# Absorbed query products of an attention layer, made of upper and lower float32r parts

## The diff under test

The folded weights leave PSUM as float32r `a1_hi`, `a2_hi` (both by ScalarE now), and VectorE subtracts each from the PSUM value into `a1_lo`, `a2_lo`; `a_1` and `a_2` are gone. The query latents are split too, `cq_hi` by ScalarE and `cq_lo` by GpSimd. Each group of absorbed products is upper x upper + upper x lower + lower x upper, twelve float32r matmuls in place of four float32 ones. The rotary products stay float32. The spread copy `csb` of the SiLU vector is gone: the gate's products read `csil` with a stride of zero. Turned queries 1 go to PSUM bank 2 in place of 3, and one wait of TensorE is dropped. The lower parts lie in the space of `v2`, which is written later. In the diff, declarations of semaphores and renamings are left out.

```diff
@@ -92,7 +92,7 @@
         wqp1, wqp2 = sb("wqp1", [P, NH * ROPE]), sb("wqp2", [P, BANK])
-        a_1, a_2 = sb("a_1", [P, NH * KVL]), sb("a_2", [P, BANK])
+        a1_hi, a2_hi = sb("a1_hi", [P, NH * KVL], F32R), sb("a2_hi", [P, BANK], F32R)
         b_row = sb("b_row", [P, CIN])
...
@@ -153,7 +153,11 @@
         s_last = [t[:, W3:W3 + 4 * P].rearrange("p (n k) -> p n k", n=4) for t in (x_t, x_tok)]
+        v2_at = next_place()
         v2 = sb("v2", [P, NP, HID])
+        a1_lo, a2_lo, cq_hi, cq_lo = (nc.alloc_sbuf_tensor_at(n, shape, F32R, offset=v2_at + at * 4) for n, shape, at in (
+            ("a1_lo", [P, NH * KVL], 0), ("a2_lo", [P, BANK], NH * KVL), ("cq_hi", [P, 2, P], NH * KVL + BANK),
+            ("cq_lo", [P, 2, P], NH * KVL + BANK + 2 * P)))
         rden = sb("rden", [P, NP, 2])
...
@@ -220,7 +224,7 @@
         H2_BANKS, LG_BANK = (1, 6), 7
-        QT_BANKS = (7, 3)
+        QT_BANKS = (7, 2, 7, 3)
         T_BANKS = (6, 7)
...
@@ -318,8 +322,10 @@
                 act.wait_ge(a_mm, g + 1)
-                act.activation(a_1[:].rearrange("p (b c) -> p b c", b=2)[:, :, g * P * 2:(g + 1) * P * 2],
+                act.activation(a1_hi[:].rearrange("p (b c) -> p b c", b=2)[:, :, g * P * 2:(g + 1) * P * 2],
                                ps[:, A1_BANK:A1_BANK + 2, g * P * 2:(g + 1) * P * 2], ACT.Copy).then_inc(a1_done, 1)
+                cols = slice(g * 2 * P, (g + 1) * 2 * P)
+                act.activation(a2_hi[:, cols], ps[:, A2_BANK, cols], ACT.Copy).then_inc(a2_done, 1)
...
@@ -334,8 +340,8 @@
             act.wait_ge(cqt_mm, 1)
-            act.activation(cq_t1[:], ps[:, CQT_BANK, 0:P], ACT.Copy, scale=q_s[:, 0:1]).then_inc(cqt_done, 1)
-            act.activation(cq_t2[:], ps[:, CQT_BANK, P:2 * P], ACT.Copy, scale=q_s[:, 1:2]).then_inc(cqt_done, 1)
+            act.activation(cq_t[:, 0, :], ps[:, CQT_BANK, 0:P], ACT.Copy, scale=q_s[:, 0:1]).then_inc(cqt_done, 1)
+            act.activation(cq_t[:, 1, :], ps[:, CQT_BANK, P:2 * P], ACT.Copy, scale=q_s[:, 1:2]).then_inc(cqt_done, 1)
             act.wait_ge(cq_done, 2)
...
@@ -380,6 +386,8 @@
             take_a1(0)
+            act.wait_ge(cqt_done, 2)
+            act.activation(cq_hi[:], cq_t[:], ACT.Copy).then_inc(cqhi_done, 1)
             take_keys()
...
@@ -529,10 +537,17 @@
-            def take_a2(g):
-                dve.wait_ge(a_mm, g + 1)
+            def lower_a1(g):
                 cols = slice(g * 2 * P, (g + 1) * 2 * P)
-                dve.tensor_copy(a_2[:, cols], ps[:, A2_BANK, cols]).then_inc(a2_done, 1)
+                dve.wait_ge(a1_done, g + 1)
+                hi, lo = (t[:].rearrange("p (b c) -> p b c", b=2)[:, :, cols] for t in (a1_hi, a1_lo))
+                dve.tensor_tensor(lo, ps[:, A1_BANK:A1_BANK + 2, cols], hi.bitcast(F32), ALU.subtract).then_inc(alo_done, 1)
+
+            def lower_a2(g):
+                cols = slice(g * 2 * P, (g + 1) * 2 * P)
+                dve.wait_ge(a2_done, g + 1)
+                dve.tensor_tensor(a2_lo[:, cols], ps[:, A2_BANK, cols], a2_hi[:, cols].bitcast(F32),
+                                  ALU.subtract).then_inc(alo_done, 1)
...
@@ -608,17 +623,17 @@
             key_tokens(1)
             key_squares(0)
             key_squares(1)
-            take_a2(0)
+            lower_a1(0)
             key_latents(0)
             key_latents(1)
+            lower_a2(0)
             dve.wait_ge(ld["rope"], 16)
             rotary_keys(0)
             rotary_keys(1)
             rotary_products(0)
             rotary_products(1)
-            take_a2(1)
-            dve.wait_ge(csil_done, 1)
-            dve.tensor_copy(csb[:], csil[:].unsqueeze(2).to_broadcast([P, KH, P])).then_inc(csb_done, 1)
+            lower_a1(1)
+            lower_a2(1)
             c, n = half(rope_c, 1), half(rope_n, 1)
             dve.wait_ge(qrot_done, 4)
...
@@ -834,6 +849,8 @@
             latent_factor(1)
+            pool.wait_ge(cqhi_done, 1)
+            pool.tensor_tensor(cq_lo[:], cq_t[:], cq_hi[:].bitcast(F32), ALU.subtract).then_inc(cqlo_done, 1)
             pool.wait_ge(ld["rope"], 16)
...
@@ -923,7 +940,7 @@
                 for k in range(KH):
-                    mm = pe.matmul(ps[:, bank, 0:wmod.shape[2]], csb[:, k, :], wmod[:, k, :], start=(k == 0),
+                    mm = pe.matmul(ps[:, bank, 0:wmod.shape[2]], csil[:, k:k + 1].to_broadcast([P, P]), wmod[:, k, :], start=(k == 0),
                                    stop=(k == KH - 1))
...
@@ -997,14 +1014,12 @@
-            def products(w1, w2, banks, first, width):
+            def rotary_products():
                 for odd in range(2):
-                    at = odd * BANK + first
-                    pe.matmul(ps[:, banks[odd], 0:width], cq_t1[:], w1[:, at:at + width], start=True, stop=False)
+                    pe.matmul(ps[:, ROT_BANKS[odd], :], cq_t[:, 0, :], wqp1[:, odd * BANK:(odd + 1) * BANK], start=True, stop=False)
                 for odd in range(2):
                     rows = slice(QL2 * odd, QL2 * (odd + 1))
-                    pe.matmul(ps[:, banks[odd], 0:width], cq_t2[rows, :], w2[rows, first:first + width], start=False,
-                              stop=True).then_inc(qp_mm, 1)
+                    pe.matmul(ps[:, ROT_BANKS[odd], :], cq_t[rows, 1, :], wqp2[rows, :], start=False, stop=True).then_inc(qp_mm, 1)
...
@@ -1013,7 +1028,21 @@
                     pe.wait_ge(qabs_done, 2)
-                products(a_1, a_2, ABS_BANKS[g], 4 * KVL * g, 4 * KVL)
+                pe.wait_ge(alo_done, 2 * g + 2)
+                pe.wait_ge(cqhi_done, 1)
+                pe.wait_ge(cqlo_done, 1)
+                width, first = 4 * KVL, 4 * KVL * g
+                for i, (c, a) in enumerate(((cq_hi, a1_hi), (cq_hi, a1_lo), (cq_lo, a1_hi))):
+                    for odd in range(2):
+                        at = odd * BANK + first
+                        pe.matmul(ps[:, ABS_BANKS[g][odd], 0:width], c[:, 0, :], a[:, at:at + width], start=(i == 0), stop=False)
+                for i, (c, a) in enumerate(((cq_hi, a2_hi), (cq_hi, a2_lo), (cq_lo, a2_hi))):
+                    for odd in range(2):
+                        rows = slice(QL2 * odd, QL2 * (odd + 1))
+                        mm = pe.matmul(ps[:, ABS_BANKS[g][odd], 0:width], c[rows, 1, :], a[rows, first:first + width],
+                                       start=False, stop=(i == 2))
+                        if i == 2:
+                            mm.then_inc(qp_mm, 1)
...
@@ -1033,7 +1062,7 @@
             pe.wait_ge(ld["wqp"], 48)
-            products(wqp1, wqp2, ROT_BANKS, 0, BANK)
+            rotary_products()
...
@@ -1068,12 +1097,12 @@
                 for i in range(4):
-                    mm = pe.transpose(ps[:, QT_BANKS[j % 2], i * P:(i + 1) * P], q_tok[:, 4 * j + i, :], ident)
+                    mm = pe.transpose(ps[:, QT_BANKS[j], i * P:(i + 1) * P], q_tok[:, 4 * j + i, :], ident)
                 mm.then_inc(qt_mm, 1)
...
                 pe.wait_ge(ld["mod_ga"], 16)
-                pe.wait_ge(csb_done, 1)
+                pe.wait_ge(csil_done, 1)
                 modulation(GA_BANK, wmod_b[:, :, 0:HID]).then_inc(ga_mm, 1)
...
@@ -1086,7 +1115,6 @@
             turn_queries(0)
-            pe.wait_ge(a1_done, 2)
             turn_queries(1)
...
```

More of the change, by code:

```diff
@@ L120, in build @@
         table_s = sb("table_s", [P, 1])
-        csil, csb = sb("csil", [P, KH]), sb("csb", [P, KH, P])
+        csil = sb("csil", [P, KH])
         w_c = w_c_all[:].rearrange("p (k n) -> p k n", k=KH)
@@ L129, in build @@
         q_s = sb("q_s", [P, 2])
-        cq, cq_t1, cq_t2 = sb("cq", [P, 2 * P]), sb("cq_t1", [P, P]), sb("cq_t2", [P, P])
+        cq, cq_t = sb("cq", [P, 2 * P]), sb("cq_t", [P, 2, P])
         ssq, ms, rms = sb("ssq", [P, NT + 1]), sb("ms", [P, NT + 1]), sb("rms", [P, NT + 1])
@@ L174, in build @@
         ld_exp = [sem(f"ld_exp{e}") for e in range(E)]
-        (stored, set_done, csil_done, csb_done, mod_mm, mod_done, cab_done, sab_done, mean_mm, bias_mm, wc_done,
+        (stored, set_done, csil_done, mod_mm, mod_done, cab_done, sab_done, mean_mm, bias_mm, wc_done,
          brow_done) = (sem(n) for n in (
-             "stored", "set_done", "csil_done", "csb_done", "mod_mm", "mod_done", "cab_done", "sab_done", "mean_mm",
+             "stored", "set_done", "csil_done", "mod_mm", "mod_done", "cab_done", "sab_done", "mean_mm",
              "bias_mm", "wc_done", "brow_done"))
@@ L186, in build @@
             "krot_done", "kpe_done", "kv_done", "kt_mm", "kt_act", "kt_dve", "ve_done"))
-        a_mm, a1_done, a2_done, qp_mm, qrot_done, qpe_done, qabs_done, qt_mm, qt_act, qt_dve, qpart_done, qe_done = (
-            sem(n) for n in ("a_mm", "a1_done", "a2_done", "qp_mm", "qrot_done", "qpe_done", "qabs_done", "qt_mm",
+        a_mm, a1_done, a2_done, alo_done, cqhi_done, cqlo_done, qp_mm, qrot_done, qpe_done, qabs_done, qt_mm, qt_act, qt_dve, qpart_done, qe_done = (
```

(5 more changed lines are left out.)

## The computation

```python
h = _layernorm(x) * (1 + ca) + sa                      # x: 1024 tokens of 256, adaLN
q = rmsnorm(h @ wq_a.T, q_a_ln_w) @ wq_b.T             # 192 query latents; 16 heads of 128 + 64
q_nope, q_pe = (q[..., :NOPE], q[..., NOPE:])
ckv = h @ wkv_a.T
kv = rmsnorm(ckv[..., :KV_LORA], kv_a_ln_w)            # 64 key/value latents
w = wkv_b.reshape(NH, NOPE + VH, KV_LORA)
q_absorb = w[:, :NOPE, :]
out_absorb = w[:, VH:, :]
q_abs = jnp.einsum('bhsd,hdc->bhsc', q_nope, q_absorb)
scores = (einsum('bhsc,btc->bhst', q_abs, kv) + einsum('bhsd,bxtd->bhst', q_pe, k_pe)) * SCALE
# causal softmax, attention over kv, out_absorb, wo, gated residual;
# then adaLN, a router that takes 2 of 8 experts, their gated MLPs, gated residual
```

## The kernel as it stood

| what | us |
|---|---|
| time, median of 3 runs | 110.0 (109.44 to 110.69) |
| the profiled execution's own time | 109.62 |
| its span, slowest core (others from 105.3) | 107.8 |
| PE busy | 101.6 (94%) |
| VectorE busy | 73.2 (68%) |
| ScalarE busy | 66.1 (61%) |
| GpSimd busy | 61.1 (57%) |
| from 22 to 30 us: PE / VectorE / ScalarE / GpSimd busy | 8.00 / 7.24 / 2.45 / 6.07 |
| from 30 to 34 us: PE / VectorE / ScalarE / GpSimd busy | 4.00 / 2.97 / 3.83 / 0.38 |

### Its profile

One profiled execution on the slowest core, in us unless ns is written; L12 is line 12 of the kernel. 1 busy time (PEld: TensorE's weight loads), 2 busy tenths in 40 slices (PEclk: granted clock), 3 DMA queues, 4 the chain that ended last, 5 costly groups with the idle time before them and its releaser, 6 DMA issues.

```text
span 107.8 us, 2460 instructions; the slowest of 8 cores (105.3 to 107.8 us)
## 1 busy us (share of the span) xinstructions
PE 101.6 (94%) x890; PEld 85.3 (79%) x890; DVE 73.2 (68%) x218; ACT 66.1 (61%) x169; POOL 61.1 (57%) x56
## 2 busy tenths in 40 slices
PE   6999999589999999999999999999999999999890
PEld 6988789535977968786978899989879788898690
DVE  0015698779896797699889978787965575630661
ACT  3105386602598469598997979898777731421920
POOL 0000227594920099995392066759698757999940
PEclk9999999999999999999999999999999999999999
DMA  1899999999999999996100000000000000000001
GB/s 32 226 222 320 328 271 285 323 337 338 355 302 334 346 342 343 365 334 267 66 0 6 0 0 6 0 3 0 6 0 0 0 0 3 3 6 0 0 0 49
DMA packets 4316, 15.69 MB, mean 145 GB/s; under 512 B 592, under 2 KB 1360, under 8 KB 4048
## 3 DMA queue, kind: packets, MB, share of 16 engines
q1 hardware_dynamic: 4016, 15.44, 44.0%
q10 hardware_dynamic: 288, 0.10, 0.5%
HBM read 15.40 MB, written 0.13 MB: 144 GB/s over the span
## 4 chain that ended last, share of the span: by engine, by line
PE 75%; DMA 13%; SPq 6%; ACT 1%; issue 1%; DVE 0%; DVEq 0%; ACTq 0%
DMA wqp<-in_wqp 13%; PE ps L1279 11%; PE ps L1103 7%; PE ps L1176 6%; PE ps L1301 6%; PE ps L1170 5%; PE ps L1136 4%; PE ps L1121 4%; PE ps L1059 4%; PE ps L1003 3%; PE ps L1202 3%; PE ps L1146 3%; PE ps L1006 2%; PE ps L1192 2%; PE ps L1288 2%; PE ps L926 2%
## 5 line engine op out<-in xcount | busy, mean ns | idle before, releaser
L885 POOL TENSOR_TENSOR lo_first<-w_first,w_hi 128x1536 fp32r<-128x1536 f32 x4 | 13.8, 3456 | 10.6 <-ACT w_hi L423 10.6
L807 POOL TENSOR_TENSOR rstd<-var_e,half_neg 128x4 f32<-128x4 f32 (+1 forms) x3 | 2.6, 869 | 15.4 <-DVE var_e L545 15.4
L402 ACT ACTIVATE probs<-ps,neg_use 128x128 f32<-128x128 f32 x32 | 9.1, 370 | 1.1 <-DVE neg_use L662 1.0
L781 DVE TENSOR_TENSOR act_lo<-ps,act_hi 128x256 fp32r<-128x256 f32 x8 | 3.4, 424 | 8.1 <-ACT act_hi L498 7.9
L932 PE MATMUL ps<-warm_mat 128*128 128x128 f32 x38 | 7.7, 384 | 1.0 <-DVE k_tok L515 1.0
L932 PEld LDWEIGHTS ps<-warm_mat 128*128 128x128 f32 x38 | 7.4, 296 | 1.1 <-DVE k_tok L515 1.0
L1176 PE MATMUL ps<-k_tok,probs_t 128*64 128x65 f32 x192 | 7.4, 226 | 0.0
L1170 PEld LDWEIGHTS ps<-v_either,probs_t 128*128 128x128 f32 x48 | 6.4, 190 | 1.2 <-issue 0.7
L1176 PEld LDWEIGHTS ps<-k_tok,probs_t 128*64 128x64 f32 x192 | 6.2, 137 | 1.0
L1170 PE MATMUL ps<-v_either,probs_t 128*128 128x130 f32 x48 | 6.8, 277 | 0.1
L498 ACT ACTIVATE act_hi<-ps 128x256 fp32r<-128x256 f32 x8 | 3.0, 380 | 6.2 <-PE ps L1288 6.2
(11 more groups left out here) (222 smaller groups left out, 301.8 us busy)
## 6 DMA issues: line engine op xcount, KB each, us to landing
w_first<-in_w_exp SPq DMA_DIRECT2D x4, 768.0 KB, 21.7
wo<-in_wo SPq DMA_DIRECT2D x2, 1024.0 KB, 19.7
wqn<-in_wqn SPq DMA_DIRECT2D x2, 768.0 KB, 14.8
wqn<-in_w_exp SPq DMA_DIRECT2D x2, 768.0 KB, 24.6
x_tok<-in_xk SPq DMA_DIRECT2D x2, 512.0 KB, 10.1
wmod_b<-in_wmod_b SPq DMA_DIRECT2D x1, 768.0 KB, 22.2
x_t<-in_w_exp SPq DMA_DIRECT2D x1, 768.0 KB, 25.0
x_tok<-in_w_exp SPq DMA_DIRECT2D x1, 768.0 KB, 27.3
```

Of the source, the lines that this page charges most:

```text
L402: act.activation(probs[:, p % 2, u * P:(u + 1) * P], sx(p % 2)[:, u * P:(u + 1) * P], ACT.Exp, bias=bias[:, u:u + 1]).then_inc(exp_x, 1)
L885: return pool.tensor_tensor(w_parts[e][1][:, ks, parts], w_exp[e][:, ks, parts], w_parts[e][0][:, ks, parts].bitcast(F32), ALU.subtract)
```

## On the chip

Slower: a run takes 0.75% more time than it did.

The changed kernel took 110.56 us (median of 6 runs, 110.36 to 112.75) against 109.65 us (109.30 to 110.69) of the kernel before beside it: ratio 1.0075, 95% interval 1.004 to 1.011, so 0.8 us slower, clear of noise and inside 1%. The ratio leaves out the one run of 112.75 us, in which a core had a lower granted clock (0.985) than the others. The profiled execution took 110.36 us, its span is 108.6 us on the slowest core.

A forecast was written before the change was run, and what follows sets the result against it. TensorE was taken to bound the stage where the change acts, without idle time until about 84 us. The sum was 110.0 - 0.4 (shorter products) + 0.1 (new waits) = 109.7 us, range 108.9 to 110.7.

The forecast's parts named there:

- no idle time from the landing of the rotary weights: TensorE, from the rotary weights' landing at 21.83 us until about 84 us: never idle, so a microsecond it saves reaches the end.
- the forecast's sum: Whole kernel: 110.0 us, less 0.4 for shorter absorbed products, plus 0.1 for new waits, makes 109.7 us.
- A group of products was to fall from 1.50 to 1.2 to 1.4 us: TensorE's absorbed products: twelve float32r matmuls take 1.2 to 1.4 us a group, a gain of 0.2 to 0.5 for both.
- GpSimd's subtraction, priced at 0.74 us: GpSimd, off the path: one added subtraction of 0.74 us, most of it falling in a wait.
- VectorE was to end its rotary products 0.5 us later: VectorE, off the path: two subtractions, 0.67 + 0.42 us, replace each 0.42 us copy; rotary products end some 0.5 us later.
- New waits of 0 to 0.3 us: An allowance of 0 to 0.3 us for new waits, entered in the sum as 0.1 us.
- The way to end slower that was named: VectorE and GpSimd nearly full: turned keys, turned queries, second products each wait 0.5 us, giving 111.1 us; slower by over 1% 0.15.

## Review

### Why the prediction was wrong

The prediction was 109.7 us, a little faster, in 108.9 to 110.7. The kernel became 0.8 us slower (ratio 1.0075, interval 1.004 to 1.011); the time of 110.56 us lies in the range, the direction was missed.

The main cause of the measured outcome is GpSimd's one new subtraction, the lower part of the query latents, 0.73 us long. It stands where GpSimd and VectorE share the rotary keys, and it delays VectorE's rotary products, GpSimd's rotary sums and TensorE's turned queries by 0.67 us, counted from the last key projection. With that subtraction alone left out, VectorE's rotary products started at 8.53 us instead of 9.20 (8.52 before the change) and the kernel took 109.54 us, ratio 1.0019 to before. With VectorE's two first subtractions left out instead, which are 1.10 us of work, they still started at 9.13 us and the ratio was 1.0061.

Point by point:

- TensorE was taken to have no idle time from the landing of the rotary weights, so that a microsecond it saves reaches the end. This is the step that failed. It was read from the slowest core alone, where the rotary weights landed late and TensorE waited 1.48 us for them. On six of the eight cores TensorE waited 0.36 to 0.79 us for the rotary keys before the change. In the kernel before, the changed one and six variants of it, the queries were turned 3.07 to 3.08 us after VectorE's rotary products started (medians), whatever TensorE had to do in between. So VectorE and GpSimd set the pace up to the turned queries, and TensorE's saving in the first group was worth nothing: with no subtraction at all the queries were turned at 11.61 us, against 11.60 before. Where the weights landed late, TensorE did set the pace and the change still lost: on the core of each profile where that wait was longest (1.48 us before, 1.56 after) the stretch to the first scores of the last keys took 17.27 and 17.82 us; there the second group waited for VectorE's lower parts. In the terms of the forecast's sum, 0.1 us of new waits came out as 0.98, and the gain of 0.4 as 0.23.
- A group of products was to fall from 1.50 to 1.2 to 1.4 us, a gain of 0.2 to 0.5 us for both (these prices make it 0.2 to 0.6). This step was right: counted as the 1.50 us was, from the end of the work ahead to its own end, a group took 1.26 to 1.30 us after the change, on one core 0.73 us for the six matmuls on 128 rows and 0.55 for the six on 64, where 0.71 and 0.51 were priced. The gain is 0.24 us a group, and only the second group's counts: without any subtraction the whole stretch was 0.24 us shorter, the most that this change could bring in this order of work.
- GpSimd's subtraction, priced at 0.74 us, was to fall mostly into a wait. The size was right (0.73), the wait was not there. GpSimd's waits before the change lie ahead of the latents' factors (1.33 us) and behind the rotary keys (1.61 us), and the subtraction stands between them: GpSimd went from the latents' factors to the rotary keys without a pause, except for 0.16 us on the slowest core and 0.18 us on another, where it waited for the rotary table. And its cost wasn't its place in GpSimd's program alone. Beside it VectorE's instruction for the key latents took 0.94 us; beside a fill of 0.52 us put in the subtraction's place, which reads nothing from SBUF, it took 0.43. Moved behind GpSimd's first rotary keys, the subtraction held another VectorE instruction (0.70 us against 0.43), and the rotary products were as late (9.13 us). The Trainium skill, page "SBUF — State Buffer", section "Who interferes with whom", says that a VectorE instruction with two SBUF inputs contends with a GpSimd instruction that reads SBUF and not with one that only writes it; by that rule 0.94 and 0.43 us are what should be seen, and the traces agree.
- VectorE was to end its rotary products 0.5 us later because of its own subtractions (their prices, 0.67 + 0.42 us in place of a copy of 0.42, make 0.67). They were 0.68 us later, but not for that reason, so the nearness of the two sizes is luck. Its subtractions read PSUM and one SBUF tile, GpSimd's rotary instructions went on beside them, and the two engines' shared work finished almost as early: with the first two left out the rotary products started only 0.07 us earlier. They cost more, 0.32 us of the stretch, only where GpSimd's subtraction was gone, because there they alone held up the turned keys.
- New waits of 0 to 0.3 us were allowed. There were 0.67 us ahead of the turned queries, and about 0.3 us in the second group of products: from the turned queries to the gate took 2.49 us before, 2.26 with no subtractions, 2.57 in the changed kernel. So the delay in the second group is 0.31 us against what the shorter products alone would give. The sum is 0.67 - 0.23 + 0.31 = 0.75 us, as the stretch shows.
- The way to end slower that was named, waits for turned keys, turned queries and second products, has the right three places. The forecast priced three independent waits of 0.5 us (111.1 us); the first two are one delay of 0.67, met once.

### What to carry to other kernels

Where VectorE and GpSimd halve a job whose instructions read two SBUF tiles, count the two engines as one queue: 0.73 us added to GpSimd that reads SBUF delayed the shared work by 0.60 and 0.67 us in the two places where it was put. Work added to VectorE with two SBUF inputs was not tried. Work for VectorE that reads PSUM and one SBUF tile lets GpSimd go on, and 1.10 us of it cost 0.09 to 0.32 us here where 0.73 us of GpSimd's cost 0.47 to 0.70. And before a saving on the busiest engine is counted, look at the stretch on every core, with times from a common event: the slowest core of one execution may be slow for a reason that hides the usual wait.

### What the runs showed of the hardware

- VectorE's held latents instruction ended the same step after GpSimd's in both kernels: 0.27 us after the subtraction in the changed one (23.67 against 23.40), and 0.28 us after the rotary product in the kernel before (21.23 + 0.67 = 21.90 against 21.17 + 0.45 = 21.62). In the profile such a wait is not idle time but a longer instruction.
- In the changed kernel the start of the rotary products, counted from the last key projection, is the same to 0.02 us on all eight cores (9.19 to 9.21 us); in the kernel before it is 8.52 to 8.53 us on five cores and 8.60 to 8.62 on the three where GpSimd's rotary keys began 0.1 to 0.2 us later. This holds although the spans after differ by 2.4 us and the three medians of the kernel before (109.65, 109.22 and 109.36 us) by 0.4. A delay of 0.07 us could be read there that the kernel's times did not show.
